# A token loop with experts behind it: the experts in two passes, in blocks of 64 rows

**Trace summary.** How to read it: one execution, slowest core, us unless ns; L and a number is a source line. 1 busy time by engine, 2 the same in 40 slices (tenths; PEclk the granted TensorE clock), 3 DMA queues, 4 the chain that set the end, 5 groups by cost and what they waited for, 6 DMA issues and landing times.

```text
span 231.7 us, 4445 instructions
## 1 busy us (share of the span) xinstructions
PE 162.1 (70%) x1402; PEld 114.1 (49%) x1402; DVE 132.6 (57%) x470; ACT 83.7 (36%) x229; POOL 107.2 (46%) x169
## 2 busy tenths in 40 slices
PE   0898899998799987887763069999999645540000
PEld 0334455665466665664541068998988423320000
DVE  2435646685778899898877805545555422227522
ACT  2001475555255576666621025544444011100000
POOL 4004422225746666677767401232220077777760
PEclk9999999999799999999975559999999999996555
DMA  6999699999999765510110196787433411123521
GB/s 236 394 301 316 210 363 423 423 419 365 400 315 257 203 152 133 127 35 25 34 38 24 45 281 178 222 263 219 127 98 87 144 50 52 52 57 95 147 73 31
DMA packets 29213, 42.96 MB, mean 185 GB/s; under 512 B 2752, under 2 KB 21376, under 8 KB 27904
## 3 DMA queue, kind: packets, MB, share of 16 engines
q1 hardware_dynamic: 26176, 35.27, 46.6%
q0 software_dynamic: 3008, 7.34, 10.7%
HBM read 24.45 MB, written 18.15 MB: 184 GB/s over the span
## 4 chain that ended last, share of the span: by engine, by line
PE 33%; DMA 20%; POOL 15%; issue 10%; DVE 9%; SPq 6%; ACT 4%; POOLq 1%; DVEq 0%; ACTq 0%
POOL X L1085 12%; DMA expert_rows<-EW 10%; PE bank L580 7%; DMA XE<-xe 7%; PE bank L589 4%; PE scores L589 3%; PE scores L481 3%; PE scores L470 3%; PE bank L416 3%; DVE go L831 3%; SPq L306 2%; PE bank L572 2%; PE scores L572 2%; POOL expert_rows L1057 2%; ACT qm L682 2%
## 5 line engine op out<-in xcount | busy, mean ns | idle before, releaser
L1085 POOL DMA_INDIRECT X<-expert_rows,slots x32 | 30.6, 957 | 22.7 <-DMA expert_rows<-ys 13.3
L1057 POOL DMA_INDIRECT expert_rows<-xrow,slots x32 | 32.4, 1014 | 14.3 <-issue 8.3
L416 PE MATMUL bank<-X,W 128*128 128x512 f32 x48 | 28.0, 690 | 6.7 <-DVE W L770 6.5
L682 ACT ACTIVATE qm<-bank,bqm,C 128x128 f32<-128x128 f32 x64 | 24.1, 460 | 5.3 <-PE bank L449 5.3
L964 DVE TENSOR_TENSOR hT<-bank,gs 64x512 f32<-64x512 f32 x17 | 11.8, 694 | 23.9 <-ACT gs L739 23.9
L1073 POOL DMA_DIRECT2D expert_rows<-ys x12 | 9.1, 761 | 31.9 <-DVE ys L977 31.9
L481 PEld LDWEIGHTS scores<-vg,ST 64*64 64x64 f32 x512 | 16.9, 138 | 10.3 <-issue 10.3
L481 PE MATMUL scores<-vg,ST 64*64 64x16 f32 x512 | 18.3, 210 | 1.7 <-DVE ST L878 1.1
L1043 POOL TENSOR_TENSOR RS<-VE,mhalf 128x3 f32<-128x3 f32 x20 | 17.8, 888 | 1.6
L580 PE MATMUL bank<-xbT,EW 128*128 128x128 f32 x128 | 17.9, 285 | 0.0
L1042 POOL TENSOR_TENSOR VE<-MV,EPS 128x3 f32<-128x3 f32 x20 | 4.0, 198 | 28.6 <-issue 13.0
(11 more groups left out here) (132 smaller groups left out, 356.4 us busy)
## 6 DMA issues: line engine op xcount, KB each, us to landing
expert_rows<-EW SPq DMA_DIRECT2D x10, 1024.0 KB, 17.3
X<-xp SPq DMA_DIRECT2D x12, 512.0 KB, 10.9
xb<-expert_rows SPq DMA_DIRECT2D x16, 256.0 KB, 3.7
expert_rows<-ys POOLq DMA_DIRECT2D x12, 256.0 KB, 3.2
EW<-w SPq DMA_DIRECT2D x4, 512.0 KB, 5.8
EW<-wp SPq DMA_DIRECT2D x3, 640.0 KB, 6.5
XE<-xe SPq DMA_DIRECT2D x4, 384.0 KB, 13.2
expert_rows<-ys SPq DMA_DIRECT2D x4, 256.0 KB, 2.4
```

What stands on the lines that cost most here:

```text
L416: mm = nc.tensor.matmul(CONV[:, :], w, x, start=(j == 0), stop=(j == NCH + 1))
L682: nc.scalar.activation(qm[:, t % 2, m], QK[:, 0:P], ACT.Identity, bias=bqm[:, m:m + 1], scale=head[:, m:m + 1])
L1057: pool.indirect_dma_start(buf, bass.IndirectOffsetOnAxis(ap=slots[:, k, t:t + 1], axis=0), xrow[:, t % XR], None).then_inc(sent[t % XR], 16)
L1085: pool.indirect_dma_start(pr[:, t, k], None, buf, bass.IndirectOffsetOnAxis(ap=slots[:, k, t:t + 1], axis=0)).then_inc(pr_in[t // TS], 16)
```

**Timings so far.**

| what | value |
|---|---|
| time, median of three runs | 237.83 us |
| the profiled execution: its own time, its span | 233.63 us, 231.7 us |
| mean granted TensorE clock | 0.902 |
| busy: PE, PEld, DVE, ACT, POOL | 162.1, 114.1, 132.6, 83.7, 107.2 us |
| L1085 POOL indirect gathers, 32 | 30.6 us busy, 957 ns each |
| L1057 POOL indirect sends, 32 | 32.4 us busy, 1014 ns each |
| L964 DVE gated product, 17 | 11.8 us busy, 694 ns each |
| chain that ended last: PE, DMA, POOL, issue, DVE | 33%, 20%, 15%, 10%, 9% of the span |

**Computes.**

```python
h = tok(x)                                  # patch convolution, layer norm, dense
h = h + attn(layernorm(h))
xf = layernorm(h).reshape(-1, 128)
top, idx = top_k(sigmoid(xf @ gate_w.T), 2)
top = top / (top.sum(-1) + 1e-20) * 2.5
# pos: rank of the pair in its expert, in order of tokens; pairs from rank 256 on are dropped
buf[idx, pos] = xf                          # 64 experts x 256 rows
y = (silu(buf @ w1) * (buf @ w3)) @ w2      # per expert: 128 -> 64 -> 128
routed = sum over k of y[idx, pos] * top    # dropped pairs count 0
h = h + routed + (silu(xf @ sw1) * (xf @ sw3)) @ sw2
```

**Modification.** The tiles are split at tile 9. Tiles 0 to 8 write to rows 0 and on of each expert's old area, tiles 9 to 15 to a second area of 64 rows an expert, where what exceeds 64 rows goes to the end of the expert's old area. The experts run once for each part: eight groups of eight experts with 64 rows each, and one group for blocks beyond the first 64 rows (eight blocks; more of them run in a late branch, which is taken when a list needs it). Of the first pass the units 0 to 5 stand in the loop's steps 15 to 20, the rest behind the loop, then the second pass, then the shared experts as before. SyncE issues all loads and stores of the experts, and loads the second pass's first rows behind the first pass's stores. GpSimd gathers the tiles 0 to 8 when the first pass is stored and the tiles 9 to 15 when the second is. The last sends leave a step earlier. In the first pass the groups share one bank each for the turned rows and for the gate products, in the second two. Two experts share a 128-row tile of rows, and the products with w2 are 64x64 quadrants; ScalarE evacuates one half of the results, VectorE the other.

```diff
-BLK = 128
-EG = 4
+TA = 9
+SB = 64
+PE_EX = 2
+EG = 8
+EP = EG // PE_EX
 NEG = NE // EG
-NOV = 32
+NGP = NEG + 1
+NJ = CAP // SB - 1
+NOV = 40
+NX = NOV // EG - 1
 NWL = 4
...
+            sp.wait_ge(filled, 16 * FILLS)
+            sp.wait_ge(bmain_filled, 16 * BFILLS)
+            sp.wait_ge(spare_filled, 16)
             for n in range(XR):
-                sp.wait_ge(sent[n], 16 * TOPK * (NT // XR))
+                sp.wait_ge(sent[n], 16 * TOPK * len(range(n, TA, XR)))
             for q in range(NW):
-                load_rows(q)
+                load_a(q)
             sp.wait_ge(list_ready, 1)
...
+            load_over(OVA, 0, 0)
+            for q in range(NW, NEG):
+                load_a(q)
+            for q in range(NEG):
+                store_a(q)
+            for n in range(XR):
+                sp.wait_ge(sent[n], 16 * TOPK * len(range(n, NT, XR)))
+            for q in range(B0, B0 + NW):
+                load_b(q)
+            store_over(OVA, 0, 0)
+            sp.wait_ge(list_ready, 2)
+            load_over(OVB, 1, 0)
+            for q in range(B0 + NW, OVB):
+                load_b(q)
+            for q in range(B0, OVB):
+                store_b(q)
+            store_over(OVB, 1, 0)
+            sp.wait_ge(more_ready, 1)
+            more = sp.value_load(ovn[0:1, 0:1], min_val=0, max_val=NX)
...
+            def places_b(t):
...
+                both = O[:, 0:2 * NE].rearrange("p (w e) -> p w e", w=2)
+                for k in range(TOPK):
+                    nc.tensor.matmul(both, before[:, :], OH[:, t % 4, k].unsqueeze(1).broadcast_to([P, 2, NE]),
+                                     start=(k == 0), stop=False)
+                for k in range(TOPK):
+                    mm = nc.tensor.matmul(both, ones[:, :], accb[:, t % 3, :, k], start=False, stop=(k == TOPK - 1))
+                mm.then_inc(pos_ps, 1)
...
+            def turn_rows(q):
+
+                pe.wait_ge(xb_in[place_of(q)], loaded(q))
...
+                for p in range(EP):
+                    mm = nc.tensor.transpose(tr_bank(q)[:, p * P:(p + 1) * P], xb[:, place_of(q), p], ident)
+                mm.then_inc(xbT_ps, 1)
+
+            def gate_up(q):
...
+                for e in range(EG):
+                    p, a = e // PE_EX, e % PE_EX
+                    w = w13o[:, e] if is_over(q) else W13[:, q % NGP * EG + e]
+                    at = (a * EP + p) * SB
+                    mm = nc.tensor.matmul(gu_bank(q)[:, at:at + SB], w, xbT[:, q % 2, p, a * SB:(a + 1) * SB],
+                                          start=True, stop=True)
+                mm.then_inc(gu_ps, 1)
+
+            def down(q):
...
+                for p in range(EP):
+                    for a in range(PE_EX):
+                        half = slice(a * HID, (a + 1) * HID)
+                        w = w2o[half, p] if is_over(q) else W2[half, q % NGP * EP + p]
+                        mm = nc.tensor.matmul(y_bank(q, a)[half, p * P:(p + 1) * P], hT[half, q % 2, p], w,
+                                              start=True, stop=True)
+                mm.then_inc(ey_ps, 1)
+
+            def unit(q0, k):
+
+                if k < NGP:
+                    turn_rows(q0 + k)
+                if 0 <= k - 1 < NGP:
+                    gate_up(q0 + k - 1)
+                if 0 <= k - 2 < NGP:
+                    down(q0 + k - 2)
+
...
             embed(0)
             for i in range(LAST):
                 conv_step(i, 0)
...
                     attend(i - 3)
                 if i + 1 < NT:
                     embed(i + 1)
+                if i > SOONEST:
+                    unit(0, early_unit(i))
                 if 0 <= i - 5 < NT:
                     places(i - 5)
                 if 0 <= i - 2 < NT:
...
                 if FIRST2 <= i <= LAST2:
                     turn(i)
                 conv_step(i, 1)
+                if i == SOONEST:
+                    unit(0, 0)
                 if 0 <= i - 4 < NT:
                     logits(i - 4)
                 if 0 <= i - 1 < NT:
...
+            for k in range(DONE, UNITS):
+                unit(0, k)
+            for k in range(UNITS):
+                unit(B0, k)
             for p in range(NS):
                 shared_up(p)
...
+            def place_b(t):
+
+                nc.vector.tensor_scalar(bend[:, :], topi[:, t, 0:TOPK], float(SB), SB - 0.5, ALU.mult, ALU.add)
+                s = step(nc.vector.tensor_scalar(bflip[:, :], topi[:, t, 0:TOPK], float(CAP + SB),
+                                                 float(CAP + SB - 1 - BMAIN), ALU.mult, ALU.add))
+                dve.wait_ge(pos_ps, t + 1)
+                if t == TA:
+                    nc.vector.tensor_copy(counts[:, 0], O[:, 2 * NE:3 * NE])
+                nc.vector.tensor_tensor(
+                    mpos[:, :, :, :],
+                    O[:, 0:2 * NE].rearrange("p (w e) -> p w e", w=2).unsqueeze(1).broadcast_to([P, TOPK, 2, NE]),
+                    OH[:, t % 4].unsqueeze(2).broadcast_to([P, TOPK, 2, NE]), ALU.mult).then_inc(pos_read, 1)
+                dve.wait_ge(pos_read, t + 1)
+                s = step(nc.vector.tensor_reduce(pos[:, :, :], mpos[:, :, :, :], AX.X, ALU.add))
+                dve.wait_ge(dve_step, s)
+                own_pos, all_pos = pos[:, :, 0], pos[:, :, 1]
+                nc.vector.tensor_tensor(bpast[:, :], own_pos, bend[:, :], ALU.subtract)
+                nc.vector.tensor_scalar(over[:, t], all_pos, CAP - 0.5, None, ALU.is_gt)
+                s = step(nc.vector.scalar_tensor_tensor(out=bflip[:, :], in0=own_pos, scalar=-2.0, in1=bflip[:, :],
+                                                        op0=ALU.mult, op1=ALU.add))
+                dve.wait_ge(dve_step, s)
+                s = step(nc.vector.scalar_tensor_tensor(out=bflip[:, :], in0=bpast[:, :], scalar=0.0, in1=bflip[:, :],
+                                                        op0=ALU.is_gt, op1=ALU.mult))
+                dve.wait_ge(dve_step, s)
+                s = step(nc.vector.scalar_tensor_tensor(out=bslot[:, :], in0=own_pos, scalar=float(BMAIN),
+                                                        in1=bflip[:, :], op0=ALU.add, op1=ALU.add))
+                dve.wait_ge(dve_step, s)
+                nc.vector.scalar_tensor_tensor(out=slots[:, :, t], in0=over[:, t], scalar=drop[:, t:t + 1], in1=bslot[:, :],
+                                               op0=ALU.mult, op1=ALU.max).then_inc(slot_ready, 1)
+
...
+            def list_blocks(half):
+
+                cnt = counts[:, half]
+                for j in range(NJ):
+                    ins = nc.vector.scalar_tensor_tensor(
+                        out=cand[:, half, j * NE:(j + 1) * NE], in0=cnt, scalar=SB * (j + 1) + 0.5,
+                        in1=left[:, j * NE:(j + 1) * NE], op0=ALU.is_gt, op1=ALU.mult)
+                own(ins)
+                own(nc.vector.max(ovl[:, half, 0:EG], cand[:, half]))
+                rows_of(half, 0, EG, own).then_inc(list_ready, 1)
...
+            def list_b():
+
+                dve.wait_ge(count_ps, 1)
+                own(nc.vector.scalar_tensor_tensor(out=counts[:, 1], in0=expert, scalar=-float(SB), in1=O[:, 0:NE],
+                                                   op0=ALU.mult, op1=ALU.add))
+                own(nc.vector.tensor_tensor(counts[:, 1], counts[:, 1], room[:, :], ALU.min))
+                list_blocks(1)
+                own(nc.vector.tensor_tensor(ovs[:, 0], ovs[:, 0], ovs[:, 1], ALU.max))
+                own(nc.vector.tensor_reduce(ovt[:, :], ovs[:, 0], AX.X, ALU.add))
+                nc.vector.tensor_copy(ovn[:, :], ovt[:, :]).then_inc(more_ready, 1)
+
...
+            def hidden(q):
+                dve.wait_ge(gs_ready, q + 1)
+                if q >= 2:
+                    dve.wait_ge(ey_ps, q - 1)
+                n = EP * SB
+                nc.vector.tensor_tensor(hT[0:HID, q % 2].rearrange("p e s -> p (e s)"), gu_bank(q)[HID:P, 0:n],
+                                        gs[HID:P, q % 2, 0:n], ALU.mult)
+                nc.vector.tensor_tensor(hT[HID:P, q % 2].rearrange("p e s -> p (e s)"), gu_bank(q)[HID:P, n:2 * n],
+                                        gs[HID:P, q % 2, n:2 * n], ALU.mult).then_inc(hT_ready, 1)
+
+            def evac_odd(q):
+                dve.wait_ge(ey_ps, q + 1)
+                if q >= NY:
+                    dve.wait_ge(put[q % NY], stored_to(q - NY))
+                nc.vector.tensor_copy(ys[HID:P, q % NY].rearrange("p e n -> p (e n)"), y_bank(q, 1)[HID:P, :]
+                                      ).then_inc(yo_ready, 1)
+
+            def unit(q0, k):
+
+                if 0 <= k - 1 < NGP:
+                    hidden(q0 + k - 1)
+                if 0 <= k - 2 < NGP:
+                    evac_odd(q0 + k - 2)
 
...
                     split_bias()
+                if i > SOONEST:
+                    unit(0, early_unit(i))
                 if 0 <= i - 3 < NT:
                     attended(i - 3)
                 if 0 <= i - 5 < NT:
```

(176 more changed lines are left out.)

426 lines of the change are left out of this document (220 added, 206 removed).

**Estimate beforehand.** VectorE's chain behind the last expert product was to set the end: drain to 144 us, 36 for groups and 5 for a wait give 185, plus 43 is 228; plain time, 6 us above the span, about 235 us, between 226 and 246.

**Effect.** Slower: a run takes 24.8% more time than it did.

The kernel with two passes took 297.26 us (median of ten runs, 295.76 to 308.22) against 238.19 us (236.7 to 245.55) before: a ratio of 1.248 (95% interval 1.244 to 1.252), some 59 us slower. The prediction was 235 us. The profiled execution took 293.18 us with a span of 291.4 us, at a mean granted TensorE clock of 0.819 (0.902 before).

What follows compares the result with a forecast made beforehand.

Steps and rivals of the forecast that it cites:

- the drain: End of the token loop, to the last slots: grows by 6 us for placements, 4 first list, 6 interleaved groups, ending at 144.
- The end behind the experts: After the last expert product: VectorE's shared experts, 32 adds and last store take about 43 us against 50.4 before, gaining 7.5 us.
- The wait between the passes: Between first and second pass: waiting for rows loaded behind the first pass's stores, and for the list, adds 5 us.
- The cost of a group: TensorE's work per expert group: 2.9 us instead of 2.57; 12.5 of 18 groups remain after the drain, 36 us.
- My own rival: Gate-up passes still cost 0.11 us: 1.78 us a group, not 1.2; 7 us more, 242 us; slower overall given 0.35.

**Why the prediction was wrong.**

The main cause of the measured 59 us has two parts. SyncE issues the second pass's overflow group block by block, with rows and experts read into registers, ahead of the loads of the last two ordinary groups: with fixed rows and few DMAs in its place alone the kernel took 268.3 us instead of the profiled 293.2, 24.9 us less. Of these, 20.3 us lie between the last slots and the last product, where the queue acts; the other 4.5 us lie early in the token loop, and their cause is open. And blocks of 64 rows double the weight loads of the products with w1 and w3: with half of those products' passes left out on top, at the same number of streamed columns, it took 250.1 us, 18.2 us less. Together they are 43 us. What is left is 12.6 us against the median of before and 16.5 us against its faster profiled execution; it is about what the longer drain costs, less the 10 us that the earlier gathers gained, and was not taken apart.

The prediction had three stretches: the drain to 144 us, 41 us from there to the last product (36 for groups, 5 for a wait), and 43 us behind it. They measured 172.0, 79.2 and 40.2 us. The terms in turn:

**The end behind the experts** was put at 43 us after the last product, by the shared experts' chain of eight steps, 32 adds and the last store, in place of 50.4 us before. It measured 40.2 us (251.2 to 291.4), and 40.1 to 40.2 us in every variant. This step was right, to 3 us: the gathers left the chain, and VectorE's order of work took their place.

**The wait between the passes** was put at 5 us, for rows that are loaded behind the first pass's stores and for the second list. Of the single terms this one failed by most. The wait that I had thought of measures 3.8 us, and 3.9 us with the overflow work cut to fixed rows; the one that I had not was SyncE's own time. Eight stores take 9.2 us and eight blocks of three DMAs 24 us, a block 3.0 to 3.4 us, and TensorE waited 16.6 us for the last two ordinary groups meanwhile. The kernel before had the same kind of work, but four blocks, one ahead of every second load, under groups that kept TensorE busy. I counted bytes and waits for semaphores, and not the time of the queue that issues.

**The cost of a group** was put at 2.9 us, with 1.2 us for the gate-up. It is 0.59 + 1.73 + 1.02 = 3.34 us at full clock, and 1.11 + 3.31 + 1.90 = 6.32 us at half. My own rival, that a pass costs its weight load and so 1.78 us a group, was right in size: 1.73 to 1.97 us at full clock. I had priced it at 7 us, 0.6 us for each of 12.5 groups; it was worth 18 us. With overflow work at fixed rows six of the 18 gate-ups ran at half clock, at 3.5 us in TensorE's timeline against 1.9 with half of the passes, and ten at full clock, at 1.9 against 1.06. From these rows I estimate 6 x 1.6 + 10 x 0.84, again 18 us: the other groups, those in the drain too, and the half clock were left out of the 7 us. The Trainium skill, in the page TensorE: Matmul & The Clock Gate, section "LDWEIGHTS (loading the stationary operand)", gives a load as its columns divided by 1.2 in ns, whatever the rows: 107 ns for 128 columns. The trace agrees at full clock: 1.73 us for 16 passes with 64 streamed columns, 108 ns each. At half clock it doesn't: 3.31 us for the same 16 are 207 ns each.

**The drain** was put at 144 us and measured 172.0 us, 28 us more. It was 128.1 us, plus 6 for the slots of the tiles 9 to 15, 4 for the first list of overflow blocks and 6 for the units of the first pass that stand in the loop's last steps. Without those units, and with overflow work at fixed rows, it ended at 147.5 us, 19.4 us more than before, so the 10 us for slots and list were too few. The units then took 20.0 us, not 6 (147.5 to 167.5 us): they stand on TensorE ahead of the products that the slots wait for, 6.3 us at half clock. The 4.5 us early in the loop, of open cause, make up the rest. But this is work that is done there and not later: with the units behind the loop the kernel was 9.5 us slower (span 276.0 against 266.5 us). So the drain's 44 us look like the largest loss and are not; the interleaving itself was not a mistake.

**That the clock falls because TensorE waits**, and that the time lost hangs on this, was tried and not shown. Products without a use held the granted clock at 1.00 from 120 to 130 us, where it was 0.50, and moved the last slots by 3.4 us and the span by nothing. The kernel with overflow work at fixed rows and half of the gate-up passes is still 12.6 us above the kernel before (250.2 against 237.6 us, medians of the same chip). 19.4 us of longer drain and 3.9 us of wait, less the 10.3 us of gain, are 13.0 us; that the sums agree is no proof, as they come from different kernels.

**What to carry to other kernels.**

Before a loop is split in two, price each queue for the second half as an engine: here a store with an address from a tile cost 1.2 us of the issuing queue and a plain load 0.5 us, and what stands in that queue behind them comes late however free the DMA engines are. Halving a block to get finer pieces doubles the number of weight loads: here a pass took 0.108 us with 64 streamed columns and 0.111 us with 128, the same time for half of the work. And before overlapping with the tail, look who is second in the chain: 18 gathers of 0.95 us, 17 us, left the tail, and it became 10 us shorter.

**What the hardware showed that I had not expected.**

A long busy stretch did not bring the full clock back at once. With the units behind the loop the granted clock stayed at 0.50 over 20 us in which PE was busy for 19.23 of them (windows of that kernel):

```profile
150.00:160.00 10.00, 6.76 (x32) 5.70 (x32) 6.89 (x37) 1.73 (x5) 3.71 (x4) 0.50 0.35 103
160.00:180.00 20.00, 19.23 (x111) 17.71 (x110) 4.96 (x11) 5.32 (x9) 0.00 (x0) 0.50 0.14 33
180.00:200.00 20.00, 18.69 (x196) 16.45 (x192) 8.00 (x16) 8.83 (x15) 0.00 (x0) 0.97 0.29 68
```

In the kernel before, whose experts start at 135.1 us, the granted clock was 0.63 from 135 to 140 us and 1.00 from 140 to 145 us. What makes the difference was not tried.
